# The last norm of a four-layer graph network: some rows on ScalarE, one power for the fourth lane, two queues for the last stores, and a new order of calls

### What does this kernel compute?

```python
x = _layernorm(x + _L0_gnn_ref(x, adj, ...), axis=-1)   # attention-weighted diffusion, three weight matrices
x = _layernorm(x + _L1_gnn_ref(x, adj, ...), axis=-1)   # eight heads, tanh(adj * scores)
x = _layernorm(x + _L2_gnn_ref(x, adj, ...), axis=-1)   # one softmax weight per node times x @ W_v.T
x = _layernorm(x + _L3_gnn_ref(x, adj, ...), axis=-1)   # three graph convolutions
...
def _layernorm(x, axis=-1, eps=1e-05):
    m = jnp.mean(x, axis=axis, keepdims=True)
    v = jnp.var(x, axis=axis, keepdims=True)
    return (x - m) / jnp.sqrt(v + eps)
```

### Which lines change?

In the last norm the rows of both graphs of lane l2 and of the first graph of l3 are computed on ScalarE as scale times input plus a shift; VectorE prepares the shift, -mean times the reciprocal deviation, one value for each node (`norm_shift`). The epsilon and the power of lane l3 are done once for both graphs. The store of l3's first graph is issued from ScalarE's queue, the other seven from SyncE's. Beside this, the lists of calls of TensorE, ScalarE and VectorE are in a new order over the whole kernel; the diff is cut to the new functions, the last norm, and some of the moves.

```diff
+        self.shift = sb(f"shift{n}", [P, G])
...
             def store(t):
                 for b in range(G):
-                    sp.wait_ge(x_ready[3], t.at(G, b + 1))
+                    if t is l3 and b == 0:
+                        continue
+                    if t is l2:
+                        sp.wait_ge(act_rows_ready, b + 1)
+                    else:
+                        sp.wait_ge(x_ready[3], t.at(G, b + 1) if t is not l3 else 2 * G + 1)
                     sp.dma_start(out_dram[t.n][:, b], t.x4[:, b]).then_inc(stored, 16)
...
         # TensorE's list
             a_y2(l1, 0)
+            has_weights(2)
             a_y2(l1, 1)
-            has_weights(2)
+            has_consts()
             a_si(l0)
...
             c_s3(l2, 1)
             c_s3_lo(l2, 1)
+            c_out(l2, 0)
             c_s3(l3, 0)
-            c_out(l2, 0)
+            c_out(l2, 1)
             c_s3_lo(l3, 0)
-            c_out(l2, 1)
             c_s3(l3, 1)
...
         # ScalarE's list
+            def last_rows(t, b):
+                act.wait_ge(shift_ready, b + 1 if t is l2 else G + 1)
+                act.activation(t.x4[:, b, :], t.yo[:, b, :], ident_f, bias=t.shift[:, b:b + 1],
+                               scale=t.rs[3][:, b:b + 1]).then_inc(act_rows_ready, 1)
+
+            def store_first(t):
+                act.wait_ge(act_rows_ready, G + 1)
+                act.dma_start(out_dram[t.n][:, 0], t.x4[:, 0]).then_inc(stored, 16)
...
             c_s3(l3, 0)
             c_s3(l3, 1)
+            last_rows(l2, 0)
+            last_rows(l2, 1)
+            last_rows(l3, 0)
+            store_first(l3)
...
         # VectorE's list
+            def norm_shift(t, graphs):
+                part = slice(graphs[0], graphs[-1] + 1)
+                dve.wait_ge(rs_ready[3], norm_step(3, t, graphs))
+                dve.scalar_tensor_tensor(t.shift[:, part], t.mv[3][:, part, 0], -1.0, t.rs[3][:, part],
+                                         ALU.mult, ALU.mult).then_inc(shift_ready, 1)
...
             norm_stats(0, l2)
+            lo_of_weights(7)
             norm_aggr(0, l2)
-            norm_eps(0, l1)
-            norm_rows(0, l1)
+            lo_of_weights(5)
+            norm_eps(0, l2)
+            norm_rows(0, l2)
+            a_sum(0, l3)
             a_x1_lo(l1)
-            lo_of_weights(6)
...
             a_scores(l2, 0)
-            lo_of_weights(5)
             a_sum(1, l0)
...
             c_wmin(l0)
-            lo_of_weights(7)
             b_x2_lo(l2)
...
             norm_stats(3, l3, [0])
             c_sum(l3, 1)
+            norm_eps(3, l2, [1])
+            norm_stats(3, l3, [1])
             norm_aggr(3, l3, [0])
-            norm_stats(3, l3, [1])
-            norm_eps(3, l3, [0])
             norm_aggr(3, l3, [1])
-            norm_rows(3, l2, [0])
-            norm_eps(3, l3, [1])
-            norm_rows(3, l2, [1])
-            norm_rows(3, l3, [0])
+            norm_shift(l2, [0])
+            norm_eps(3, l3)
+            norm_shift(l2, [1])
+            norm_shift(l3, [0])
             norm_rows(3, l3, [1])
...
         # GpSimd's list
-            norm_scale(3, l3, [0])
-            norm_scale(3, l3, [1])
+            norm_scale(3, l3)
```

More of the change, by code:

```diff
@@ L280, in build @@
         x_ready = [sem(f"ln{n}_out_ready") for n in range(4)]
+        shift_ready = sem("shift_ready")
+        act_rows_ready = sem("act_rows_ready")
         edges = (W_Z, W_Y2, W_H, W_P, W_QKV, W_S1, W_S2, W_S3, W_END)
@@ L672, in _ @@
             a_xw1(l0, 0, [1])
+            start_bias()
+            start()
             a_xw1(l0, 1, [1])
-            start()
-            start_bias()
             warm(WARM[2])
-            has_consts()
             has_weights(1)
@@ L688, in _ @@
             has_bias_rows()
+            a_xw0(l1, 0)
+            a_rsum(l0)
+            a_xw0(l1, 1)
+            a_rt(l0)
             a_xw0(l0, 0)
-            a_rsum(l0)
-            a_xw0(l1, 0)
             a_rsum(l1)
-            a_rt(l0)
-            a_xw0(l1, 1)
+            a_y2(l2, 0)
+            a_xw0(l0, 1)
             a_rt(l1)
-            a_y2(l2, 0)
+            a_ty2(l0)
             a_y2(l2, 1)
@@ L699, in _ @@
             a_y2(l3, 1)
-            a_ty2(l0)
-            a_xw0(l0, 1)
             a_si(l2)
-            a_xw1(l3, 0)
[L704 to L708, removed]
+            a_tz(l0)
+            a_xw1(l2, 0)
+            a_ty2(l1)
+            a_si(l3)
+            a_rsum(l2)
+            a_xw1(l2, 1)
+            a_tz(l1)
+            a_xw1(l3, 0)
+            a_rt(l2)
+            a_rsum(l3)
             a_xw1(l3, 1)
-            a_rsum(l3)
-            a_rt(l2)
-            a_tz(l1)
+            a_rt(l3)
             a_xw0(l2, 0)
-            a_xw1(l2, 1)
             a_ty2(l2)
-            a_rt(l3)
+            a_xw0(l2, 1)
             a_x1t(l0)
-            has_c()
-            a_xw0(l2, 1)
             has_weights(3)
             a_tz(l2)
+            a_xw0(l3, 0)
             a_ty2(l3)
+            a_x1t(l1)
+            a_xw0(l3, 1)
             a_xpt(l0)
-            a_xw0(l3, 0)
-            a_xw0(l3, 1)
-            a_x1t(l1)
+            has_weights(7)
             a_tz(l3)
+            a_x1t(l2)
+            has_c()
+            a_xp(l0)
             a_xct(l0)
-            a_xp(l0)
             a_xpt(l1)
             a_scores(l0, 0)
-            a_x1t(l2)
             a_xp(l1)
             a_xct(l1)
+            a_xpt(l2)
             a_scores(l0, 1)
             a_scores(l1, 0)
+            a_xp(l2)
             a_x1t(l3)
-            a_xpt(l2)
+            a_xct(l2)
             a_xht(l0, 0)
             a_xht(l0, 1)
-            a_xp(l2)
-            a_xct(l2)
             a_scores(l1, 1)
@@ L751, in _ @@
             a_xct(l3)
+            has_weights(4)
+            b_x2t(l0)
             a_xh(l1)
-            b_x2t(l0)
             a_xht(l2, 0)
             a_xht(l2, 1)
-            has_weights(4)
             a_scores(l3, 0)
@@ L759, in _ @@
             b_qkv(l0, 0)
-            has_weights(5)
             a_scores(l3, 1)
             b_qkv(l0, 1)
+            has_weights(6)
+            c_ak(l0)
             b_x2t(l1)
-            c_ak(l0)
             b_x2t(l2)
@@ L767, in _ @@
             a_xht(l3, 0)
+            has_weights(5)
             a_xht(l3, 1)
@@ L770, in _ @@
             a_xh(l3)
+            b_qkv(l1, 1)
             b_qkv(l2, 0)
-            b_qkv(l1, 1)
+            c_ak(l1)
             b_qkv(l2, 1)
-            c_ak(l1)
             c_ax(l0)
-            has_weights(6)
             c_wt(l1)
+            b_x2t(l3)
             c_ak(l2)
-            b_x2t(l3)
             c_h1(l0)
             c_wt(l2)
-            has_weights(7)
             b_qkv(l3, 0)
-            b_qkv(l3, 1)
             c_s2(l0)
             c_s2_lo(l0)
+            b_qkv(l3, 1)
+            c_h2(l0)
             c_ak(l3)
-            c_h2(l0)
             c_ax(l1)
+            c_s3(l0, 0)
             c_wt(l3)
-            c_s3(l0, 0)
             c_s3(l0, 1)
             c_ax(l2)
+            c_h1(l1)
             c_s3_lo(l0, 0)
-            c_h1(l1)
             c_s3_lo(l0, 1)
+            c_h1(l2)
             c_out(l0, 0)
-            c_h1(l2)
             c_s2(l1)
+            c_s2(l2)
             c_s2_lo(l1)
             c_ax(l3)
-            c_s2(l2)
             c_s2_lo(l2)
             c_h2(l1)
+            c_out(l0, 1)
             c_h1(l3)
@@ L807, in _ @@
             c_s3(l1, 0)
+            c_s3_lo(l1, 0)
             c_s2(l3)
-            c_s3_lo(l1, 0)
-            c_out(l0, 1)
             c_s2_lo(l3)
             c_s3(l1, 1)
+            c_s3_lo(l1, 1)
             c_out(l1, 0)
-            c_s3_lo(l1, 1)
             c_h2(l3)
@@ L956, in c_s3 @@
                 act.activation(t.s[:, b], t.half(b, 1), copy).then_inc(s_ready[3], 1)
+            def last_rows(t, b):
[5 more added lines that the diff above has]
+                act.dma_start(out_dram[t.n][:, 0], t.x4[:, 0]).then_inc(stored, 16)
             load_first()
             start()
+            split_weights(0, 0)
             xa_hi(l0, [0])
-            split_weights(0, 0)
+            split_weights(0, 1)
             xa_hi(l0, [1])
-            split_weights(0, 1)
             split_weights(1, 0)
@@ L970, in _ @@
             a_y2(l0)
+            xa_hi(l2)
             a_y2(l1)
-            xa_hi(l2)
             a_exp(l0)
@@ L975, in _ @@
             a_exp(l1)
+            a_zed(l0)
             a_y2(l2)
-            split_weights(3)
             split_weights(4)
             a_y2(l3)
-            a_zed(l0)
+            split_weights(6)
             a_exp(l2)
+            split_weights(7)
+            a_zed(l1)
             a_exp(l3)
-            a_zed(l1)
+            split_weights(3)
+            split_weights(5)
             a_zed(l2)
@@ L987, in _ @@
             a_xpt(l0)
-            split_weights(6)
             a_x1_hi(l1)
+            has_biases()
+            a_x1_hi(l2)
+            a_xp(l0)
             a_xct(l0)
```

(149 more changed lines are left out.)

### What does the profiler show before the change?

The page is one execution under the profiler, slowest core; times in us unless marked ns, Lnnn a source line. Parts: engine busy times, 40 slices in busy tenths (PEclk is TensorE's granted clock), DMA queues, the critical chain, the costliest instruction groups (busy, mean ns, idle before and its releaser), DMA issues.

```text
span 116.7 us, 2478 instructions; the slowest of 8 cores (116.0 to 116.7 us)
## 1 busy us (share of the span) xinstructions
PE 108.0 (93%) x944; PEld 99.7 (85%) x944; DVE 83.5 (72%) x252; ACT 63.0 (54%) x142; POOL 18.1 (15%) x34
## 2 busy tenths in 40 slices
PE   5989999999999999999999999999989999999900
PEld 5989989999999997978987868989979999999700
DVE  0415895068866479944999999988989972479990
ACT  2715640733043557596958377138759687967200
POOL 6000700000302040200022020220130100014260
PEclk9999999999999999999999999999999999999996
DMA  2998999500000000000000000000000000002204
GB/s 73 208 263 249 336 268 191 189 0 3 0 0 6 0 0 8 0 0 6 0 0 0 6 0 0 0 0 6 3 0 0 0 6 0 0 0 87 93 15 164
DMA packets 5462, 6.35 MB, mean 54 GB/s; under 512 B 838, under 2 KB 4166, under 8 KB 5452
## 3 DMA queue, kind: packets, MB, share of 16 engines
q1 hardware_dynamic: 5020, 5.68, 16.8%
q10 hardware_dynamic: 432, 0.53, 2.0%
HBM read 5.16 MB, written 1.05 MB: 53 GB/s over the span
## 4 chain that ended last, share of the span: by engine, by line
PE 45%; DVE 28%; DMA 7%; ACT 5%; POOL 5%; issue 4%; SPq 2%; POOLq 1%; DVEq 0%
DMA w_raw<-in_wraw 7%; PE ps L350 5%; DVE space L1114 5%; PE ps L352 5%; PE ps L351 5%; POOL rs L1429 5%; DVE st L1091 4%; PE ps L380 4%; DVE space L1195 4%; PE ps L515 3%; PE ps L451 3%; PE ps L473 2%; DVE space L1244 2%; DVE space L1226 2%; PE ps L373 2%
## 5 line engine op out<-in xcount | busy, mean ns | idle before, releaser
L1429 POOL TENSOR_TENSOR rs<-ve,neg_half 128x2 f32<-128x2 f32 (+1 forms) x20 | 14.0, 701 | 85.4 <-DVE ve L1107 85.4
L350 PE MATMUL ps<-w_hi,split 128*128 128x256 f32 (+2 forms) x64 | 20.5, 320 | 0.0
L351 PE MATMUL ps<-w_lo,split 128*128 128x256 f32 (+2 forms) x64 | 18.9, 295 | 0.0
L352 PE MATMUL ps<-w_hi,split 128*128 128x256 f32 (+2 forms) x64 | 18.8, 294 | 0.0
L860 ACT ACTIVATE space<-ps 128x512 f32<-128x512 f32 x20 | 11.7, 596 | 11.8 <-PE ps L451 7.7
L1114 DVE TENSOR_SCALAR space<-space,mv,rs 128x256 f32<-128x256 f32 x32 | 11.9, 407 | 2.8 <-POOL rs L1429 2.5
L1091 DVE BATCH_NORM_STATS2 st<-space 128x6 f32<-128x256 f32 x32 | 12.4, 418 | 0.3
L350 PEld LDWEIGHTS ps<-w_hi,split 128*128 128x128 f32 x64 | 12.2, 191 | 0.3 <-issue 0.2
L351 PEld LDWEIGHTS ps<-w_lo,split 128*128 128x128 f32 x64 | 12.1, 190 | 0.2
L352 PEld LDWEIGHTS ps<-w_hi,split 128*128 128x128 f32 x64 | 12.1, 189 | 0.0
L1195 DVE TENSOR_TENSOR space<-ps,space 128x1024 f32<-128x1024 f32 x8 | 9.6, 1217 | 2.9 <-PE ps L515 2.9
(11 more groups left out here) (95 smaller groups left out, 241.6 us busy)
## 6 DMA issues: line engine op xcount, KB each, us to landing
w_raw<-in_wraw SPq DMA_DIRECT2D x5, 256.0 KB, 7.3
space<-in_x SPq DMA_DIRECT2D x4, 256.0 KB, 6.1
out<-space SPq DMA_DIRECT2D x8, 128.0 KB, 1.9
space<-in_xT SPq DMA_DIRECT2D x3, 256.0 KB, 7.5
space<-in_aT SPq DMA_DIRECT2D x4, 128.0 KB, 7.1
w_raw<-in_wraw SPq DMA_DIRECT2D x1, 384.0 KB, 7.0
wv_cols<-in_wvT ACTq DMA_DIRECT2D x1, 262.5 KB, 6.5
w_raw<-in_wraw ACTq DMA_DIRECT2D x2, 128.0 KB, 3.6
```

Of the source, the lines that this page charges most:

```text
L350: pe.matmul(dst, left[1], right[0], start=start, stop=False, skip_group_check=True)
L351: pe.matmul(dst, left[0], right[1], start=False, stop=False, skip_group_check=True)
L352: return pe.matmul(dst, left[0], right[0], start=False, stop=stop, skip_group_check=True)
L1429: pool.tensor_tensor(t.rs[n][:, part], t.ve[n][:, part], neg_half[:, part], ALU.pow)\
```

### How long did it take before?

| what | value |
|---|---|
| median of 3 runs | 119.9 us (119.61 to 119.98) |
| profiled execution, its own time | 118.45 us |
| its span on the slowest core | 116.7 us (the 8 cores: 116.0 to 116.7) |
| TensorE matmul busy | 108.0 us, 93% |
| VectorE busy | 83.5 us, 72% |
| ScalarE busy | 63.0 us, 54% |
| GpSimd busy | 18.1 us, 15% |

### Did it help?

New time over old: 1.013, so slower.

| kernel | median | runs | ratio to the kernel before |
|---|---|---|---|
| before | 119.98 us (119.61 to 120.42) | 8 | |
| changed | 120.94 us | 8 | 1.013, 95% interval 1.0082 to 1.0178 |

The change makes the kernel 1.3% slower. The profiled execution took 120.68 us against 118.45 us before.

The account below looks back on a forecast made before the run. A short serial chain was taken to set the end at the last norm, with VectorE tightest from 60 to 80 us. 119.9 - 0.2 (last norm) - 0.3 (dense stretch, other moves) = 119.4 us, range 118.3 to 120.5 us.

Parts of the forecast that it names:

- a lighter dense stretch and all other moves: VectorE from 60 to 80 us, 18.78 us busy of 20: two weight subtractions leave; with other moves, 0.3 us gain.
- The last norm: At the kernel's end, one of two successive GpSimd powers leaves the serial chain: gain of 0.1 to 0.3 us.
- The single power: GpSimd, last norm: the power left starts near 112.7 instead of 112.35 us, ends near 113.3 instead of 113.5 us.
- taken as hidden: Last norm: the three row operations that go to ScalarE ran beside the powers and were mostly hidden; no size given.
- the queue: SyncE's last four stores, 1.80 us of issue: hardly what the last store waits for; may give another 0.1 us.
- The stated other side: Subtractions moved ahead, 0.68 us each at 40.82 us, delay the third lane's first norm; TensorE waits: 120.5 us; slower 0.28.

### Why was the prediction wrong?

**The outcome and its main cause.** The kernel became 1.3% slower, where 0.4% faster was forecast. The larger part comes from the new order of calls, and in it from the start, not from the last norm. TensorE's small products of `wv_cols` were moved ahead of the second product of lane l0, so that TensorE waits for their transfer, which lands after 8 us, with nothing to do in the meantime: 1.10 us on the slowest core, and 0.40 to 0.78 us on three others. That alone, put into the kernel before, made it 0.78% slower (interval 0.30 to 1.26%). Put back alone in the changed kernel, it took the loss from 1.30 to 0.76% (with intervals that overlap); put back together with the wait for weight section 2, which had moved ahead of the last `y2` product in the same list (`y2` is the next group, 258 columns each), to 0.43% (0.21 to 0.65%). In the kernel before, the move lengthened the median core by 0.37 us and made late cores, over 1 us behind the median, more frequent: 15% of the cores, against 4 or 6% before, by which of the longer runs are counted. With eight cores, the slowest of which counts, that was a late core in 6 of 9 runs. The new last norm alone cost 0.44% (0.02 to 0.87%; median core +0.36 us). The order of all other calls lengthened the median core by 0.52 us, without a difference of time that is clear of its interval. 0.37 + 0.36 + 0.52 = 1.25 us, and the median core of the changed kernel is 1.29 us longer than that of the kernel before (in other sets of runs).

**The step that failed most: the 0.3 us that were taken as a gain for a lighter dense stretch and all other moves, "an estimate that no row proves".** It was read from VectorE's share alone, which was called the tightest, though the same row showed TensorE busy for 19.45 us of the 20. VectorE did become lighter from 60 to 80 us, 17.27 instead of 18.78 us of 20, though only one of the two weight subtractions had stood in that stretch (0.68 us at 70.46 us; the other was at 56.48 us). But TensorE too was less busy there, 18.89 instead of 19.45 us, and from the first `y2` product to the last sum the way became 0.25 us longer. The traces show two new waits on it: 0.34 us at 34.35 us, where VectorE's epsilon of the first lane now stands behind the second lane's statistics, and 0.57 us at 68.37 us, where a transposition that had filled a wait for ScalarE now stands behind it. A shorter wait elsewhere gives back a part (80 to 90 us: TensorE busy 9.94 instead of 9.63 us). The prediction did not price the move at the start at all, although the trace of the kernel before showed TensorE idle for 0.35 us at that very wait, with one product more ahead of it. This one product of 0.36 us now stands behind the wait, and the start of the `y2` products moved by 0.40 us in the mean. Four of the eight cores show no wait there, and on two of them TensorE had been held up earlier (1.35 and 0.82 us), so that not all of the 0.40 us need be due to the move.

**The low clock, which was not considered.** On two cores of the profiled execution TensorE, after its idle time of 1.10 and 0.78 us, ran at 1.2 GHz: the granted clock was 0.57 from 11 to 15 us, 23 matmuls ran in that stretch instead of 36, and the last sum came 1.5 us later. The Trainium skill, page "TensorE: Matmul & The Clock Gate", section "Part 1: The HAM clock gate", knows two such states, 1.2 and 2.4 GHz, and says that activity releases the throttle. The trace agrees on the two levels: products of 258 columns start 0.21 us apart at the one and 0.12 us at the other. Waits of 0.74 and 1.01 us at the same transfer on cores of other kernels, and one of 1.35 us ahead of an earlier product on core 2 of the changed kernel, were followed by no fall, so that it isn't told by the length of one wait alone.

**The last norm: forecast as a gain of 0.1 to 0.3 us, measured as a loss.** From the last sum to the end it takes 5.43 instead of 5.22 us. Three terms were off. The single power covers two columns and took 0.70 us, where 0.6 us was reckoned. It started 1.52 us after the last sum had begun, where 1.35 us was reckoned. And the rows that went to ScalarE were taken as hidden: the last of them is the end of the chain. It takes 0.60 us, not the 0.41 us of VectorE's rows, and starts when its shift is ready, 0.12 us after VectorE's own last rows; the store then waits for it. The Trainium skill, page "ScalarE: Activation LUTs", section "What ACT_TABLE_LOAD costs", gives 186 ns + 0.833 ns for each column and about 93 ns more for each operand that is read for each partition. By this an estimate for 256 columns with scale and bias is 585 ns. The trace agrees: 584 to 600 ns, against 0.38 us for ScalarE's copies of the same size. The second queue did shorten SyncE's issue, 1.32 us for three stores instead of 1.80 us for four, but the queue was not what ended last.

**The stated other side.** A loss to 120.5 us was named, through weight subtractions that delay the third lane's first norm. The direction came true by another way. On core 0 of the changed kernel TensorE takes up the third lane's rows at 40.98 us without a wait that the trace shows; it is the first lane's rows that it waits for, 0.34 us at 34.35 us. This belongs to the rest of the order, whose share is the 0.52 us above, and how the 0.52 us divides was not measured by a run.

**What stays open.** The kernel before had late cores too, and its eight times beside the changed kernel (119.61 to 120.42 us) are above its profiled 118.45 us; the spans of its cores in those runs are not listed. So it isn't known how many late cores the ratio of 1.013 holds on the side of the kernel before. What the wait for weight section 2 costs by itself was not settled: it is 1.01 us on one core of the changed kernel, but putting it back as well did not shorten the median core. How the cost of the start divides between wait and clock was not settled: with dummy products put into the wait no core of the profile fell to the low clock at this place, but the `y2` products began another 0.76 us later, and the kernel was 1.07% slower than before. The shares of the start and of the new last norm are 0.78% and 0.44%, but their intervals overlap, so that their order is likely and not certain.

### What carries over to other kernels?

In a list that an engine works off in order, whatever stands ahead of a wait for a transfer is free filling, and whatever is moved behind it is exposed; price such a move by the idle time that the trace shows at this wait, on every core. On several cores look at the spread of the cores first: a delay that hit one core in seven hardly moved the median core and set the time of an eight-core run in 6 of 9 runs. Before work goes to an idle engine at the end of the chain, take its duration there from a row with the same operands, since the idle engine's last operation may become the end.

### What did the runs show of the hardware that was not expected?

The clock of TensorE fell to 1.2 GHz although the trace shows it idle, between 3.7 and 11 us, only for 0.29 and 1.10 us on one core, and for 0.37 and 0.78 us on another; each fall cost 1.5 us. A transfer of 262.5 KB, issued at the same place on all eight cores of one execution, landed between 6.2 and 6.9 us after its issue. The wait for it differed more than that, from none shown to 1.10 us, because the cores also reached it at different times: on cores 2 and 6 it landed after the same 6.9 us, but core 2 had been held up for 1.35 us ahead of it.
